# One preact block on 8 cores: the MLP moved nine slots behind its tile's norm, the convolution split by image, its offsets a 57th column

### Which function is being tuned?

```python
# x: (32, 96, 56, 56) float32; _gn: group norm over 32 groups of 3 channels and the whole image
x = x + conv(_gn(x))     # depthwise, circular over the 56 rows: y[c,h,w] = sum_k w[c,k] * (g + meta_pe)[c,(h+k)%56,w] + bias[c]
x = x + block(_gn(x))

def block(x):            # per pixel (token) of 96 channels, 8 heads of 12
    xs = tokens(x)                                           # (B, 3136, 96)
    xn = (xs - mean) / sqrt(var + 1e-5) * ln_g + ln_b
    mid = silu(xn @ fc1_w + fc1_b) @ fc2_w + fc2_b           # 96 -> 384 -> 96
    q, k, v = split(xs @ qkv_w);  q /= |q|;  k /= |k|
    attn = k^T v                                             # 12 x 12 per head, summed over the image
    o = 0.5 * v + 1/pi * q @ attn;  o /= |o|
    return channels((o + mid) @ proj_w + proj_b)
```

### What was edited?

- The MLP of a tile (fc1 and fc2) is moved from 1 and 2 slots behind the tile to 9 and 10, beside its attention output. fc2 and the projection now accumulate into one PSUM bank, and one addition of VectorE (`finish`) puts both into the image, where there were two (`mid_add` and `finish`). The high and low halves of xn are kept in rings of 10.
- The loop of 28 slots is followed by 10 more without new tiles, written as a loop; the batched tail goes away.
- Image 0 and image 1 are each convolved alone: 48 channels on rows 0 to 55 and the other 48 on rows 64 to 119, 6 parts of 8 + 8 channels. Images 2 and 3 are a pair, 12 parts. The opening holds image 0 and the first nine forward steps of image 1; everything else of the convolutions stands in the gaps, from slot 0 on.
- The raw image is turned, not the normalised one. The norm's scale is applied where the result is added back, its offset and meta_pe are carried as a 57th column of the product, which ScalarE copies out and VectorE adds. The convolution's bias goes into the second norm's mean and into `b_2`.
- The loads are cut in pieces and put in another order. The matmuls on zeros go, but for the 16 at the very start.

```diff
...
+CONV_GROUPS = [[0], [1], [2, 3]]
+ALONE, PAIRED = (0, 1), 2
+BLOCK = [0, 1, 0]
 CONV_CH = 8
...
+HALF = C // 2
+GROUPS, FWD_STEPS = len(CONV_GROUPS), S // CH
+CIRC_PIECES, CIRC_CH = 2, HALF // 2
+FWD_BY_VECTOR = (5, 7, 9, 11, 13)
...
+XT = S + 1
+X_ROWS = [0, S, 2 * S, 2 * S + SECOND]
+LAG_QKV, LAG_KEY, LAG_A, LAG_FOLD, LAG_QA = 1, 2, 2, 3, 9
+LAG_FC1, LAG_FC2 = LAG_QA, LAG_QA + 1
+XN_RING, SPLIT_RING, VQ_RING = LAG_QA + 1, LAG_FC1 + 1, LAG_QA
+SQ_RING, OT_RING, LATE_REST = 3, 3, 128
...
-FINISHED_BY_SCALAR = range(TAIL, TAIL + 2)
+SOONER = [0, 0, 1, 1, 1, 2, 2]
+SLOTS = NT + LAG_FC2
 def qa_slot(n):
-    return n + LAG_QA if n < TAIL - 1 else TAIL_SLOTS[n - TAIL + 1]
+    return n + LAG_QA - (SOONER[n - TAIL] if n >= TAIL else 0)
...
+def opening():
+    fwd, setup, conv = forward(0), [("setup", p) for p in range(5)], conv_parts(0)
+    aggr, mean, var, shift = gn_steps("in", 0)
+    steps = stats("in", 0) + fwd[0:3] + [aggr, mean] + fwd[3:5] + [var] + fwd[5:8] + [shift] + fwd[8:11] + [("pet", 0)] + fwd[11:14]
+    steps += conv
+    back, mid, ahead = quads(["back"], 0), stats("mid", 0), forward(1)
+    for q in range(QUADS):
+        steps += back[q:q + 1] + mid[max(0, q - 1):q] + {2: setup[0:1], 4: setup[1:2], 6: setup[2:3]}.get(q, [])
+    aggr, mean, var, shift = gn_steps("mid", 0)
+    others = stats("in", 1)
+    steps += mid[-1:] + [aggr] + ahead[0:2] + [mean] + setup[3:4] + ahead[2:4] + [var] + setup[4:5] + ahead[4:6] + [shift]
+    return steps + ahead[6:9]
+FILL_GAPS = tuple(range(12))
+PARTS = [
+    (forward(1)[9:], 10, 0.6),
+    (stats("in", 1), 2, 0.4),
+    (gn_steps("in", 1), 9, 3.2),
+    ([("pet", 1)], 21, 0.4),
+    (conv_parts(1), 24, 0.4),
+    (quads(["back"], 1), 29, 2.8),
+    (stats("mid", 1), 38, 3),
+    (gn_steps("mid", 1), 61, 3.8),
+    (stats("in", 2), 6, 3.6),
+    (stats("in", 3), 44, 1.6),
+    (gn_steps("in", 2), 54, 2.8),
+    (gn_steps("in", 3), 57, 3.6),
+    ([("pet", 2)], 69, 4.2),
+    (forward(2), 46, 0.8),
+    (conv_parts(2), 75, 2),
+    (pairs(2), 103, 0.2),
+    (stats("mid", 2), 115, 2.4),
+    (stats("mid", 3), 154, 10.2),
+    (gn_steps("mid", 2), 145, 1.4),
+    (gn_steps("mid", 3), 225, 3.2),
 ]
-FILLING = 8
...
-                if p == 1:
-                    sp.dma_start(const[:], consts).then_inc(s_ident, 16)
+            def load(i):
+                for p, (first, end) in enumerate(PIECES):
+                    part = slice(TILE * first, TILE * end)
...
             for dst, src in [(vecs[:], vecs_d), (pe_c[:], pe_d)]:
                 sp.dma_start(dst, src).then_inc(s_vecs, 16)
+            for piece in range(CIRC_PIECES):
+                part = slice(CIRC_CH * piece, CIRC_CH * (piece + 1))
+                sp.dma_start(circ[0:S, part], circ_d[:, part]).then_inc(s_circ[piece], 16)
+                part = slice(HALF + part.start, HALF + part.stop)
...
             for dst, src in weights:
                 sp.dma_start(dst, src).then_inc(s_const, 16)
-            sp.dma_start(x1[:, 1, :], x_d[1]).then_inc(s_load[1], 16)
-            sp.dma_start(x1[:, 2, :], x_d[2]).then_inc(s_load[2], 16)
-            for r, col in enumerate(COLUMNS):
-                sp.dma_start(circ[col:col + S], circ_d).then_inc(s_circ[r], 16)
-            for i in range(3, B):
-                sp.dma_start(x1[:, i, :], x_d[i]).then_inc(s_load[i], 16)
+            load(1)
+            sp.dma_start(circ[0:S, HALF:], circ_d[:, HALF:]).then_inc(s_circ[-1], 16)
...
-            def conv_fwd(i, q):
-                dst = bank_for(("fwd", i, q))
-                place, count = xg_place(i, q)
-                pe.wait_ge(s_xg[place], count)
+            def offsets(g):
+                dst = bank_for(("pet", g))
+                pe.wait_ge(s_pe_s, CONV_GROUPS[g][-1] + 1)
+                src = pe_s[:, CONV_GROUPS[g][0]:CONV_GROUPS[g][-1] + 1, :].rearrange("p i h -> p (i h)")[:, 0:rows_of(g)]
+                pe.transpose(dst[0:rows_of(g), 0:C], src, ident[0:C, 0:C]).then_inc(s_pet, 1)
+            def conv_fwd(g, j):
+                dst = bank_for(("fwd", g, j))
+                if j == 0:
...
                 for k in range(CH):
-                    src = xg[:, place, k].rearrange("p r h -> p (r h)")[:, 0:CTOK]
-                    mm = pe.transpose(dst[0:CTOK, C * k:C * k + C], src, ident[0:C, 0:C])
+                    mm = pe.transpose(dst[0:rows_of(g), C * k:C * k + C], src[:, :, CH * j + k], ident[0:C, 0:C])
                 mm.then_inc(s_fwd, 1)
...
-                        for r in range(len(COLUMNS)):
-                            pe.wait_ge(s_circ[r], 16)
-                w = WP * CONV_GROUPS[g][0]
-                N, n_ch = WP * len(CONV_GROUPS[g]), CONV_CH
-                if not is_early(("conv", g, p)):
...
+                    if g == PAIRED:
+                        pe.wait_ge(s_circ[-1], 32)
+                if g == 0 and CONV_CH * p % CIRC_CH == 0:
+                    pe.wait_ge(s_circ[CONV_CH * p // CIRC_CH], 32)
                 pe.matmul(dst[0:C, 0:1], ident[0:C, 0:C], ident[0:C, 0:1], start=True, stop=True)
-                for k in range(n_ch):
-                    c = n_ch * p + k
-                    for r in COLUMNS:
-                        mm = pe.matmul(dst[r:r + S, N * k:N * k + N], circ[r:r + S, c, :], xt[r:r + S, c, w:w + N],
+                for k in range(CONV_CH):
+                    for h, r in enumerate(COLUMNS):
+                        c = CONV_CH * p + k + (HALF * h if g in ALONE else 0)
+                        mm = pe.matmul(dst[r:r + S, XT * k:XT * k + XT], circ[r:r + S, c, :], xt_of(g)[r:r + S, c, :],
                                        start=True, stop=True)
                 mm.then_inc(s_conv, 1)
             def conv_back(i, q):
                 dst = bank_for(("back", i, q))
+                g = group_of(i)
                 if q == 0:
-                    g = next(g for g, images in enumerate(CONV_GROUPS) if i in images)
-                    pe.wait_ge(s_conv_out, part_count(g, CONV_PARTS - 1))
+                    pe.wait_ge(s_conv_out, part_count(g, parts_of(g) - 1))
+                for k in range(PAIR * CH):
+                    mm = pe.transpose(dst[0:C, S * k:S * k + S], xt_of(g)[0:S, :, PAIR * CH * q + k], ident[0:S, 0:S])
+                mm.then_inc(s_back, 1)
+            def conv_pair(g, j):
+                dst = bank_for(("pair", g, j))
+                if j == 0:
+                    pe.wait_ge(s_conv_out, part_count(g, parts_of(g) - 1))
...
+                fc1(s - LAG_FC1, 0)
                 fill(1)
                 fc2(s - LAG_FC2, 0)
+                qkv(s - LAG_QKV, 1)
+                fc2(s - LAG_FC2, 1)
                 fill(2)
-                fc2(s - LAG_FC2, 1)
                 qkv(s - LAG_QKV, 2)
+                fc2(s - LAG_FC2, 2)
                 fill(3)
-                fc2(s - LAG_FC2, 2)
                 fill(4)
-                fc1(s - LAG_QKV, 1)
+                fc1(s - LAG_FC1, 1)
                 qkv(s - LAG_QKV, 3)
                 fill(5, 6)
+                fold_queries(s - LAG_FOLD)
                 to_channels(s)
-                fold_queries(s - LAG_FOLD)
                 for n in queried(s):
                     query(n)
-                fill(7)
-                fc1(s - LAG_QKV, 2)
...
                 fill(8)
+                proj(s - LAG_FC2)
+                fill(9)
+                fill(10, 11)
...
+            for s in range(NT, SLOTS):
+                fold_queries(s - LAG_FOLD)
+                qkv(s - LAG_QKV, 0)
+                qkv(s - LAG_QKV, 1)
+                fc1(s - LAG_FC1, 0)
+                fc2(s - LAG_FC2, 0)
+                qkv(s - LAG_QKV, 2)
+                for n in queried(s):
+                    query(n)
+                fc2(s - LAG_FC2, 1)
+                qkv(s - LAG_QKV, 3)
+                fc1(s - LAG_FC1, 1)
                 attend(s - LAG_A)
-                fill(9)
-                if s < NT - 1:
-                    for n in queried(s - 1):
-                        proj(n)
-                fill(10, 11)
...
+            def conv_out(g, p):
+                dve.wait_ge(s_u, part_count(g, p))
+                products = bank_of["conv", g, p][:, 0:CONV_CH * XT].rearrange("p (c n) -> p c n", c=CONV_CH)
+                for home, came, channels in halves(g):
+                    first = channels.start + CONV_CH * p
+                    ins = dve.tensor_tensor(xt_of(g)[home, first:first + CONV_CH, 0:S], products[came, :, 0:S],
+                                            spread(u_s[came, p % 2], S), ALU.add)
+                ins.then_inc(s_conv_out, 1)
...
             def conv_add(i, q):
-                dve.wait_ge(s_back, quad_count(i, q))
-                dve.scalar_tensor_tensor(out=quad_rows(i, q), in0=bank_of["back", i, q][0:C].rearrange("p (w h) -> p h w", h=SECOND)[:, 0:S, :],
-                                         scalar=vecs[:, 4:5], in1=quad_rows(i, q), op0=ALU.add, op1=ALU.add).then_inc(s_back_out, 1)
...
+            def conv_add_pair(g, j):
```

(122 more changed lines are left out.)

589 lines of the change are left out of this document (242 added, 347 removed).

### What did one profiled run look like?

One profiled execution on the slowest core, in us unless ns is written; L12 is line 12 of the kernel. 1 busy time (PEld: TensorE's weight loads), 2 busy tenths in 40 slices (PEclk: granted clock), 3 DMA queues, 4 the chain that ended last, 5 costly groups with the idle time before them and its releaser, 6 DMA issues.

```text
span 387.6 us, 8665 instructions; the slowest of 8 cores (378.2 to 387.6 us)
## 1 busy us (share of the span) xinstructions
PE 352.8 (91%) x2881; PEld 290.1 (75%) x2881; DVE 307.1 (79%) x949; ACT 266.4 (69%) x607; POOL 247.9 (64%) x330
## 2 busy tenths in 40 slices
PE   6686989998998898979999998999999999998985
PEld 2454768876887687868878887888788888886752
DVE  6378477645798899976899999998988888887595
ACT  1368377435888777856878886888788888884152
POOL 0144131003588889875889886888899989988041
PEclk9668999999999999977999999999999999998599
DMA  7998100000000000000000000300000030000016
GB/s 196 228 183 181 31 2 4 2 3 2 0 3 1 1 3 2 0 0 3 0 3 0 3 0 2 125 2 3 1 3 0 3 125 2 2 2 1 2 36 212
DMA packets 3335, 13.26 MB, mean 34 GB/s; under 512 B 1228, under 2 KB 2316, under 8 KB 2604
## 3 DMA queue, kind: packets, MB, share of 16 engines
q1 hardware_dynamic: 3292, 12.72, 13.5%
HBM read 7.91 MB, written 4.82 MB: 33 GB/s over the span
## 4 chain that ended last, share of the span: by engine, by line
PE 55%; DVE 13%; issue 10%; DMA 9%; POOL 6%; ACT 3%; SPq 2%; POOLq 0%; DVEq 0%; ACTq 0%
DMA x<-in_x 9%; PE p_out L772 4%; PE p_out L726 4%; PE p_tok L699 4%; PE p_hid L679 3%; PE p_out L679 3%; PE p_hid L680 3%; PE p_hid L681 3%; PE p_out L680 3%; PE p_out L681 3%; PE p_qkv L679 3%; PE p_qkv L680 3%; PE p_qkv L681 3%; PE p_tok L665 2%; PE p_ch L674 2%
## 5 line engine op out<-in xcount | busy, mean ns | idle before, releaser
L454 POOL TENSOR_TENSOR hid_lo<-hid,hid_hi 128x448 fp32r<-128x448 f32 x55 | 62.2, 1148 | 1.1 <-ACT hid_hi L1275 1.1
L1261 ACT ACTIVATE first<-p_qkv 112x192 f32<-112x192 f32 x112 | 36.7, 328 | 32.2 <-PE p_qkv L681 30.2
L1268 ACT ACTIVATE hid<-p_hid,b 128x448 f32<-128x448 f32 x84 | 53.6, 638 | 7.5 <-PE p_hid L681 4.7
L1275 ACT CAST hid_hi<-hid 128x448 fp32r<-128x448 f32 x84 | 48.2, 575 | 7.4 <-PE p_out L681 6.5
L1402 POOL TENSOR_TENSOR ln_r<-ln_ve,pool_k 112x4 f32<-112x4 f32 x28 | 28.2, 1007 | 27.2 <-DVE ln_ve L990 26.7
L1411 POOL TENSOR_TENSOR xn_lo<-xn,xn_hi 96x448 fp32r<-96x448 f32 x28 | 31.8, 1137 | 11.8 <-ACT xn_hi L1245 11.7
L1006 DVE TENSOR_REDUCE ss<-first 112x32 f32<-112x384 f32 x56 | 30.6, 546 | 9.4 <-ACT first L1262 9.3
L679 PE MATMUL p_qkv<-w_qkv_lo,xn_hi 96*112 96x288 f32 x112 | 35.9, 320 | 0.0
L679 PE MATMUL p_out<-hid_lo,w_2p_hi 128*96 128x448 f32 x84 | 32.7, 389 | 3.3 <-issue 3.3
L1262 ACT COPY first<-p_qkv 112x192 f32<-112x192 f32 x112 | 35.5, 317 | 0.0
L460 POOL TENSOR_TENSOR shared<-shared,y 112x384 f32<-112x384 f32 x27 | 23.4, 873 | 18.3 <-DVE y L1047 18.3
(11 more groups left out here) (204 smaller groups left out, 1015.1 us busy)
## 6 DMA issues: line engine op xcount, KB each, us to landing
x<-in_x SPq DMA_DIRECT2D x3, 1176.0 KB, 19.1
out<-x SPq DMA_DIRECT2D x3, 1176.0 KB, 6.3
shared<-in_circ SPq DMA_DIRECT2D x2, 1176.0 KB
out<-x SPq DMA_DIRECT2D x7, 168.0 KB, 2.6
x<-in_x SPq DMA_DIRECT2D x3, 336.0 KB, 4.5
hid<-in_fc_w SPq DMA_DIRECT2D x2, 144.0 KB, 5.6
const<-in_consts SPq DMA_DIRECT2D x1, 208.0 KB, 5.5
x<-in_x SPq DMA_DIRECT2D x1, 168.0 KB, 6.6
```

What stands on the lines that cost most here:

```text
L454: ops.tensor_tensor(hid_lo[:, m], hid[:, m], hid_hi[:, m].bitcast(F32), ALU.subtract).then_inc(s_hid_lo[m], 1)
L1261: nc.scalar.activation(sqr[:, k, :], src[0:TOK, 0:2 * C], ACT.Square, scale=ROOT_SCALE)
L1268: nc.scalar.activation(hid[:, m], p_hid[:, 0:TILE], ACT.Silu, bias=b_1[:, m:m + 1]).then_inc(s_silu, 1)
L1275: nc.scalar.copy(hid_hi[:, m], hid[:, m]).then_inc(s_hid_hi, 1)
```

### What were the times without the change?

| | before |
|---|---|
| time, median of 3 runs | 387.74 us |
| the profiled execution | 389.39 us |
| its span on the slowest core (378.2 to 387.6 over the cores) | 387.6 us |
| TensorE (PE) busy | 352.8 us, 91% |
| VectorE (DVE) busy | 307.1 us, 79% |
| ScalarE (ACT) busy | 266.4 us, 69% |
| GpSimd (POOL) busy | 247.9 us, 64% |
| granted clock of TensorE, mean | 0.951 |
| the same from 12 to 30, 150 to 200 and 360 to 370 us | 0.63, 0.90, 0.67 |
| TensorE busy from 200 to 340 us | 136.9 of 140 us |

### What was predicted before the run?

The prediction took TensorE to bound the kernel where tiles flow and VectorE slots 0 to 8. It summed 50 + 99 + 174 + 57 + 3 = 383 us, shaded to 380, range 366 to 396.

### Did it help?

The kernel now needs 12.6% more time.

The changed kernel takes 437.62 us (median of 4 runs, 433.92 to 440.3); the kernel before took 387.98 us beside it. The ratio is 1.126, 95% interval 1.115 to 1.137: slower, by about 49 us. The ratio and its interval leave out the executions in the chip's second, slower state, among them the 440.3 us here and one of 404.39 us of the kernel before. The profiled execution took 433.92 us, its slowest core 432.1 us, 44.5 more than the 387.6 before. The eight cores lie between 424.8 and 432.1 us with clocks from 0.803 to 0.823, so this is no matter of one core.

The account below looks back on a forecast made before the run.

Parts of the forecast that it names:

- the sum's own terms: Whole kernel: 50 us opening, 99 slots 0 to 8, 174 slots 9 to 27, 57 ten last slots, 3 last store.
- the term for slots 9 to 27: Slots 9 to 27: 19 slots holding what a full slot held, at about 9.1 us each, 174 us.
- the bound named for slots 0 to 8: Slots 0 to 8: VectorE bounds them, about 50 us convolution work plus 45 own work; with waits 11 us each, 99.
- the way to the other side: Opening at TensorE's lower clock ends at 57 us; bank queue makes first nine slots 11.5 us each; 394 us; slower 0.25.
- The opening: Before the first slot: slots begin at 50 us, about 36 us sooner than the 85.7 us before.
- the forecast's own counter-case: Opening without matmuls on zeros: TensorE falls to its lower clock and the opening ends at 57 us; whole 394 us.
- A full slot: Slots where tiles flow: 8.9 us from one turn to tokens to the next; about 9.1 us in slots 9 to 27.
- The end: Ten last slots: an MLP each, about 5.7 us, with waits 5.7 to 6; 57 us, plus 3 for a last store.
- VectorE's normalisation: The L955 normalisation, 19.3 us of VectorE, goes altogether.
- the addition saved per tile: Slots 9 to 27: VectorE has one addition less, which TensorE's bound hides.

### Why was the prediction wrong?

The forecast was 380 us, from 366 to 396, with a chance of 0.68 for faster. It was 437.6, slower by the ratio 1.126. By the four stages, cut at the starts of slots 0, 9 and 27, with the sum's own terms (the term for slots 9 to 27 split at 9.1 us a slot; 19 of them make 173 us, not the 174 put down, so the sum here is 382 and not 383), against the slowest core of the changed kernel:

| | forecast us | measured us | kernel before us |
|---|---|---|---|
| opening | 50 | 55.8 | 85.7 |
| slots 0 to 8 | 99 | 122.5 | 75.5 |
| slots 9 to 26 | 164 | 174.3 | 174.5 |
| slot 27 to the end | 69 | 79.5 | 51.9 |
| sum | 382 | 432.1 | 387.6 |

**The main cause of the slowdown** is TensorE's lower clock in the first nine slots, 0.56 where it had been 1.00, with TensorE busy for 93% of the time. These slots took 47.0 us longer; up to about 30 of them are the clock's by the estimate below, the rest is convolution moved there from the opening. The second cause is work that now runs after the last tile's turn, where 27.6 us were added. The 29.9 us saved in the opening do not pay for the two. The difference is nearly all time in which TensorE is busy (398.0 us against 352.8). Shown for the clock: with 76 wide matmuls on zeros put between the convolution's steps in these slots, the clock came to 0.85 and the stage fell from 122.5 to 109.3 us although TensorE had more to do; the whole took 423.0 us. Estimated: those 76 cost 76 x 0.215 us = 16 us themselves (0.215 us from one to the next at the upper level, in the same run), so the lower clock cost about 13 + 16 = 29 of the 122.5 us; 94 of them, at a clock of 0.91, give 13 + 20 = 33 in the same way. These are upper ends: a stage of 89 to 93 us would leave VectorE, busy for 84 us of it, almost no wait. Even so the stage would be longer than the 75.5 before, since 14 of the 20 convolution parts that the opening held are now in it; and the kernel as a whole, at 405 to 408 us, would still be slower than before.

**The step that failed first** was the bound named for slots 0 to 8: VectorE, at 50 + 45 us, with waits 11 us a slot. VectorE's work was sized a little high (85.5 us busy, forecast 95: the forecast counted 28 input statistics where 21 ran in these slots, and priced the pair's additions at the 0.68 us of a whole tile where half a tile took 0.44), but TensorE held the stage, at 13.6 us a slot. The forecast gave TensorE's work there no term of its own, and the sum has none for a lower clock. As the way to the other side it named the lower clock for the opening only, and for the slots a queue for one bank, at 11.5 us a slot and 394 us in all. In the slots it gave the loss of the matmuls on zeros no price. In the kernel before they had kept the clock up there: without them its first nine slots had 0.84 in place of 1.00.

Two runs place that. With the matmuls on zeros taken out of the kernel before, but for the first 16, it took 398.5 us, only 10 more: its opening ran at 0.64, but its slots were back at 1.00 at 114 us, 24 us after the first began. So the missing matmuls alone are not the whole loss; what they cost depends on the work around them. The changed kernel's first nine slots differ in two ways, and no run separates them: they hold 18 convolution parts in place of 4, and no MLP. The traces speak rather for the parts: in these slots both kernels had 0.50 wherever parts ran, and 1.00 again 3.5 and 5.6 us after the last of them, the changed one at 170.4 us, before its first MLP product at 179.1 us. Parts alone do not decide either, as the opening of the kernel before, without its matmuls on zeros, had 1.00 from 76.6 us on with parts between turns of 120 rows. With such matmuls put back into the opening alone, that had a clock of 0.81 in place of 0.59 and still took 7.4 us longer, the slots stayed at 0.57, and the whole took 441.1 us: the clock of the opening was not the loss. That run also shows how the slots lose it: they began at 1.00, TensorE stood nearly idle for 4 us at the first turns, the clock fell at 65.9 us, and it came back only at 124 us.

The Trainium skill ("TensorE: Matmul & The Clock Gate", "HAM oscillation — how this bites in real kernels") states the rule for keeping the clock as one of no long idle gaps of TensorE. The trace here agrees on that fall at 65.9 us, after 4 us nearly idle. Two things in the traces go beyond it. With two matmuls on zeros ahead of each part the clock also fell at 87.7 us, among turns and q, k, v, where TensorE had not paused for more than 0.3 us since 78 us. And a lack of gaps did not bring it back: in the changed kernel TensorE was busy for all of the 30 us from 130 to 160 us and had 0.50 throughout. The Trainium skill also says ("TensorE: Matmul & The Clock Gate", "Part 4: PE-mode transpose") that a transpose does not count as busy in the way a matmul does. The traces agree in part only: with two matmuls on zeros ahead of each part and none elsewhere, a stretch of turns and q, k, v had 0.50 from 91 to 103 us; but in the changed kernel the clock rose at 170.4 us in the midst of turns of 120 rows that had begun at 168.1 us, and where the two differ the measurement decides.

**The opening** was forecast at 50 us, measured 55.8, with a clock of 0.59: a size, slightly off, in the direction that the forecast's own counter-case named (57).

**A full slot** was priced at 8.9 to 9.1 us from one undisturbed stretch; it is the same in both kernels, 8.9 and 9.0 us. But the eighteen slots 9 to 26 took 174.5 us already in the kernel before, 9.7 each, with the norm of each image and dips of the clock among them. That term was 10 us too small, and the starts of slots 9 and 27 would have given it.

**The end** was forecast at 69 us from slot 27 on and took 79.5. The forecast counted TensorE's work for the MLP and the attention output, 5.7 to 6 us a slot, took the lower figure into the sum (57 us) and added 3 us for the last store. Measured from the end of slot 27 (361.2 us): 60.2 us of work, 7.6 us of waits, for which the sum had nothing, and 3.1 us behind the last projection. PE's timeline of two such slots shows the waits:

```profile
386.24 0.55 PE L790 MATMUL p_ch<-const,late 112*96 112x112 f32 x4
387.41 0.99 PE L808 MATMUL p_out<-late,w_p 96*96 96x448 f32 x2 [0.62 <-ACT late L1225]
...
389.45 0.94 PE L768 MATMUL p_conv<-late 96*112 96x96 f32 x8
391.13 1.00 PE L768 MATMUL p_conv<-late 96*112 96x96 f32 x8 [0.74 <-DVE late L1095]
...
394.43 0.55 PE L790 MATMUL p_qkv<-const,late 112*96 112x112 f32 x4
395.59 0.99 PE L808 MATMUL p_qkv<-late,w_p 96*96 96x448 f32 x2 [0.62 <-ACT late L1225]
```

The projection stands right behind its own turn and waits 0.62 us for ScalarE's copy in four of the ten slots, and two queries in one bank wait 0.74 us for the addition between them; the projections of three such slots start at 380.19, 387.41 and 395.59 us, 7.2 and 8.2 us apart. From 362 to 432 us TensorE was idle for 10.6 us. Against the kernel before, leaving out the MLP of the last eight tiles gave back 14.0 of the 27.6 us (the end took 65.5 us, the whole 419.6). It lowered the clock to 0.74 as well, so by this one run 14.0 is at least what these MLPs add; how much of the other 13.6 belongs to them, to the clock or to the root of each slot standing alone, where three batches shared it before, stays open. With 12 matmuls on zeros added in each of nine slots of that kernel the clock there was 0.97, but the end took 73.1 us, some 23 of them for these matmuls, which could not tell.

**What held**: the opening became some 30 us shorter; VectorE's normalisation went; the addition saved per tile was hidden in full slots (VectorE busy 136.2 against 150.5 us in slots 9 to 26, time 174.3 against 174.5); the ten added slots take back what the early start gives. The sign of their sum was wrong.

### What carries over to other kernels?

Before taking filler matmuls out, or moving small matmuls and turns into another stage, read the granted clock of both stretches and price the moved work at the level it will run at: here TensorE was busy 93% of 122.5 us and still had 0.56. Wide filler matmuls restore the clock, but each stands on the engine that is the limit; here 36 of them gave back 10 us of the stage and twice as many 3 more. And price a stage that will be repeated from the starts of the stages of the whole run, not from one clean repetition, and an epilogue that is run slot by slot by its waits as well as by its work.

### What did the runs show of the hardware?

- TensorE busy without a gap does not by itself have the upper clock: with 56 x 57 products, q, k, v products of 288 columns and turns back to back, 130 to 160 us ran at 0.50. One wide matmul of 512 columns ahead of each part raised the nine slots from 0.56 to 0.65, two to 0.72, two, with one more ahead of every other step, to 0.85.
- The fall and the return are two things. In the run with matmuls on zeros in the opening only, the clock fell at 65.9 us, after TensorE had been busy for 0.5 of 4 us, and stayed at 0.50 until 124 us with TensorE busy for 55.2 of the 58 us. In the opening of the kernel before without its matmuls on zeros, 56 x 56 products between turns of 120 rows ran at 1.00 from 76.6 to 89 us: such work did not lower a clock that was up.
- Keeping the clock up can cost nearly what it gives: without its 73 matmuls on zeros the opening of the kernel before ran at 0.64 in place of 0.90 and took 90.3 in place of 85.7 us. The 73 are 16 us by 0.215 us each, an estimate; how many of them stood in waits is not shown.
